# Graph convolutions whose products read fixed line buffers, and attention whose scores are summed on VectorE

**Profiler page.** How to read it: one execution, slowest core, us unless ns; L and a number is a source line. 1 busy time by engine, 2 the same in 40 slices (tenths; PEclk the granted TensorE clock), 3 DMA queues, 4 the chain that set the end, 5 groups by cost and what they waited for, 6 DMA issues and landing times. The chain is left out here.

```text
span 4584.5 us, 48169 instructions
## 1 busy us (share of the span) xinstructions
PE 2787.7 (61%) x12639; PEld 2207.7 (48%) x12639; DVE 2125.4 (46%) x3794; ACT 982.0 (21%) x2015; POOL 2600.5 (57%) x2731
## 2 busy tenths in 40 slices
PE   5333434343333333344558899958778888858998
PEld 4333333333333333333447644446666666646665
DVE  8522222224222222224635344457778777764444
ACT  2110111111010101112324322223333333314222
POOL 6577777776777777774520142057777777741000
PEclk9655665556555666566679999978888888876999
DMA  3422122222222222222233365344444454430000
GB/s 105 104 53 53 53 53 53 53 53 72 53 53 53 53 53 53 53 52 94 75 118 105 102 218 195 160 147 139 135 139 140 134 140 140 137 107 21 16 16 24
DMA packets 200817, 409.81 MB, mean 89 GB/s; under 512 B 51763, under 2 KB 125123, under 8 KB 193636
## 3 DMA queue, kind: packets, MB, share of 16 engines
q0 software_dynamic: 102016, 246.46, 19.9%
q1 hardware_dynamic: 84868, 153.14, 9.6%
q10 hardware_dynamic: 13664, 6.91, 0.6%
HBM read 305.56 MB, written 104.44 MB: 89 GB/s over the span
## 5 line engine op out<-in xcount | busy, mean ns | idle before, releaser
L640 POOL DMA_INDIRECT ring<-t_gcn,idx x1564 | 1480.5, 947 | 531.8 <-issue 475.9
L697 PE MATMUL psum<-ring,big 128*128 x3328 | 752.4, 417 | 1244.5 <-SPq L648 1228.8
L697 PEld LDWEIGHTS psum<-ring,big 128*128 128x128 f32 x3328 | 700.3, 320 | 1296.5 <-issue 1296.5
L1521 POOL DMA_INDIRECT xs_ring<-t_msg,idx x832 | 799.5, 961 | 380.7 <-issue 253.3
L719 DVE TENSOR_TENSOR big<-big,psum 128x1024 f32 x208 | 254.0, 1221 | 1453.0 <-PE psum L697 1452.2
L667 ACT COPY psum<-zero_sum 128x1024 f32<-128x1024 f32 x208 | 211.0, 1015 | 1765.1 <-DVE big L719 1747.7
L1644 PE MATMUL psum<-xs_ring,a_hot 128*128 128x264 f32 x1456 | 405.8, 439 | 0.0
L1644 PEld LDWEIGHTS psum<-xs_ring,a_hot 128*128 128x128 f32 x1456 | 329.4, 226 | 74.5
L1409 PE MATMUL psum<-big,a_xnt 128*128 128x512 f32 x784 | 355.3, 596 | 0.5 <-ACT a_xnt L1381 0.5
L1314 POOL DMA_INDIRECT a_back<-t_y,m_addr x98 | 98.2, 1002 | 438.2 <-POOLq L1118 279.4
L217 DVE TENSOR_TENSOR big<-dloc,psum 128x1024 f32<-128x1024 f32 x208 | 252.2, 1213 | 6.4 <-PEq L622 3.8
(11 more groups left out here) (407 smaller groups left out, 4245.9 us busy)
## 6 DMA issues: line engine op xcount, KB each, us to landing
t_msg<-a_rows SPq DMA_DIRECT2D x49, 1056.0 KB, 4.0
a_near<-t_near SPq DMA_DIRECT2D x52, 512.0 KB, 4.3
ring<-t_gcn,idx POOLq DMA_INDIRECT x1564, 2.5
m_xin<-t_tok SPq DMA_DIRECT2D x105, 128.0 KB, 2.1
t_y<-m_yb SPq DMA_DIRECT2D x105, 128.0 KB, 2.0
xs_ring<-t_msg,idx POOLq DMA_INDIRECT x832
xs_ring<-in_x SPq DMA_DIRECT2D x7, 896.0 KB, 11.2
t_xs<-xs_ring SPq DMA_DIRECT2D x7, 896.0 KB, 6.4
```

Of the source, the lines that this page charges most:

```text
L640: g.indirect_dma_start(out=ring[:, p % HALF_RING * 8 + j, :], out_offset=None, in_=t_gcn[conv], in_offset=bass.IndirectOffsetOnAxis(ap=idx ...
L697: m = t.matmul(sums(q)[:, to[j], :], hot[q % 2][:, j, :], ring[:, at[j], :], start=False, stop=j == 7, skip_group_check=True)
L1521: g.indirect_dma_start(out=ring[:, slot, :, :].rearrange("p h c -> p (h c)"), out_offset=None, in_=t_msg, in_offset=bass.IndirectOffsetOnA ...
```

**Old kernel.**

| what | value |
|---|---|
| measured time, median | 4577.95 us |
| the profiled execution: own time / span | 4586.33 us / 4584.5 us |
| busy: TensorE, VectorE, ScalarE, GpSimd | 61%, 46%, 21%, 57% of the span |
| first to last fetch of the convolutions (L640) | starts 146.1 to 2120.4 us |
| first to last fetch of the attention (L1521) | starts 3005.3 to 4057.2 us |
| in 400 to 600 us (a convolution): TensorE, VectorE, ScalarE, GpSimd | 76.73, 49.37, 21.32, 151.29 us busy of 200 |
| in 3400 to 3600 us (the attention): the same | 159.59, 158.23, 65.01, 151.63 us busy of 200 |

**Computes.**

```python
# gcn_conv, called twice with edges plus one self loop per node
msg = h[s] * norm[:, None]
out = jax.ops.segment_sum(msg, d, num_segments=num_nodes) + b
...
# attention: 8 edge types, 8 heads of 32
h_src, h_dst = h_all[edge_type, src], h_all[edge_type, dst]
scores = einsum('ehd,hd->eh', h_src, attn_src) + einsum('ehd,hd->eh', h_dst, attn_dst)
scores = jnp.where(scores > 0, scores, 0.2 * scores)
amax = jnp.maximum(segment_max(scores, dst), 0.0)
w = jnp.exp(scores - amax[dst])
w = w / (segment_sum(w, dst) + 1e-12)[dst]
out = segment_sum(h_src * w[..., None], dst)
```

**Modification.** In both convolutions ScalarE copies the 8 ring slots of a group into one of three line buffers; TensorE reads hot and line at fixed places and writes 8 sums side by side, each with `start=True`, so nothing is cleared before. VectorE adds the 8 sums one by one to the node tiles that registers name. A half of the ring is free when ScalarE has copied it.

In the attention VectorE adds the two terms of the scores (TensorE summed them through the identity before) and takes the leaky maximum ahead of one transpose; the transposed scores are copied by ScalarE. The difference to the segment maximum, and the -1 of the rescale factor, are VectorE's too, and TensorE loses the second product of each pair. ScalarE copies 8 node tiles of `sdst` per half block into `laid`, which TensorE reads at fixed places.

```diff
 # convolutions, ScalarE
-                            a.copy(sums(q), zero_sum[:, 0:1].unsqueeze(2).to_broadcast([P, GROUP, HID])).then_inc(s_clear.sem, 1)
...
+                            if q >= LINES:
+                                a.wait_ge(s_used.sem, s_used.base + GROUP * (q - LINES + 1))
+                            a.wait_ge(s_c.sem, s_c.base + landed + 1)
+                            for j in range(GROUP):
+                                m = a.copy(line[q % LINES][:, j, :], ring[:, at[j], :])
+                            m.then_inc(s_moved.sem, GROUP)
 # TensorE
-                                m = t.matmul(sums(q)[:, to[j], :], hot[q % 2][:, j, :], ring[:, at[j], :],
-                                             start=False, stop=j == 7, skip_group_check=True)
...
+                            t.wait_ge(s_moved.sem, s_moved.base + GROUP * (q + 1))
+                            for j in range(GROUP):
+                                m = t.matmul(sums(q)[:, j, :], hot[q % 2][:, j, :], line[q % LINES][:, j, :], start=True, stop=True)
                             m.then_inc(s_used.sem, 8)
 # VectorE
-                            v.tensor_tensor(nodes_at, nodes_at, sums(q), ALU.add).then_inc(s_added.sem, 1)
...
+                            for j in range(GROUP):
+                                node = acc[:, v.snap(node_of[j], donate=True, min_val=0, max_val=NT - 1), :]
+                                if q + j:
+                                    v.wait_ge(s_added.sem, s_added.base + GROUP * q + j)
+                                v.tensor_tensor(node, node, sums(q)[:, j, :], ALU.add).then_inc(s_added.sem, 1)
 # attention, ScalarE: after Abs and Relu of each half block
+                            node_of = [a.alloc_register(f"a_anode{q}_{j}") for j in range(8)]
+                            a.load(node_of, nrow[0:1, q * 8:q * 8 + 8])
+                            for j in range(8):
+                                m = a.copy(laid[h][:, j, :], sdst[:, a.snap(node_of[j], donate=True, min_val=0, max_val=NT - 1), :])
+                            m.then_inc(s_upright.sem, 1)
...
-                                a.copy(plain[:], ps[1][:, 0:P]).then_inc(s_plain.sem, 1)
+                                a.copy(scoret[:], ps[1][:, 0:P]).then_inc(s_turned.sem, 1)
 # TensorE
-                                t.matmul(ps[0][:, 0:P], scoret[:], ident[:], start=True, stop=False)
-                                t.matmul(ps[0][:, 0:P], seg[1][:], less[:], start=False, stop=True).then_inc(s_cross.sem, 1)
+                                t.transpose(ps[0][:, 0:P], scoret[:], ident[:]).then_inc(s_cross.sem, 1)
...
-                                t.matmul(ps[1][:, 0:P], ring[:, slots(k), :, HD].rearrange("p j h -> p (j h)"), ident[:], start=True, stop=False)
-                                t.matmul(ps[1][:, 0:P], edst[k % 2][:].rearrange("p j h -> p (j h)"), ident[:],
-                                         start=False, stop=True).then_inc(s_cross.sem, 1)
+                                t.wait_ge(s_chain.sem, chain(k, "score"))
+                                t.transpose(ps[1][:, 0:P], score_of[:].rearrange("p j h -> p (j h)"), ident[:]).then_inc(s_cross.sem, 1)
...
-                                t.wait_ge(s_fade.sem, s_fade.base + k + 1)
+                                t.wait_ge(s_chain.sem, chain(k, "less"))
                                 t.wait_ge(s_hot.sem, s_hot.base + 2 * k + 1)
-                                t.matmul(ps[7][:, P:P + HEADS], hot[k % 2][0:1, 0, :], fade[:], start=True, stop=False)
-                                t.matmul(ps[7][:, P:P + HEADS], hot[k % 2][0:1, 0, :], minus[:], start=False, stop=True)
+                                t.matmul(ps[7][:, P:P + HEADS], hot[k % 2][0:1, 0, :], fade[:], start=True, stop=True)
 # VectorE: score
-                            v.wait_ge(s_plain.sem, s_plain.base + n + 1)
...
-                            v.scalar_tensor_tensor(scoret[:], ps[1][:, 0:P], 0.2, plain[:], ALU.mult, ALU.max).then_inc(s_chain.sem, 1)
+                            for h in range(2):
+                                half = 2 * (n % RB) + h
+                                v.wait_ge(s_row[half].sem, s_row[half].base + 128 * (n // RB + 1))
...
+                            v.tensor_tensor(edst[n % 2][:], edst[n % 2][:], ring[:, slots(n), :, HD], ALU.add).then_inc(s_chain.sem, 1)
...
+                            v.scalar_tensor_tensor(score_of[:], edst[n % 2][:], 0.2, edst[n % 2][:], ALU.mult, ALU.max).then_inc(s_chain.sem, 1)
 # VectorE: within_steps, whole_segments, and lessen after build(2 * k + 1)
-                            v.wait_ge(s_chain.sem, chain(n, "score"))
+                            v.wait_ge(s_turned.sem, s_turned.base + n + 1)
...
+                            v.tensor_tensor(scoret[:], scoret[:], seg[1][:], ALU.subtract).then_inc(s_whole.sem, 1)
...
+                        def lessen(n):
+                            v.wait_ge(s_fade.sem, s_fade.base + n + 1)
+                            v.tensor_scalar(fade[:], fade[:], -1.0, None, ALU.add).then_inc(s_chain.sem, 1)
```

More of the change, by code:

```diff
@@ L45 @@
 GROUP = 8
+LINES = 3
 PAD_DST = 1 << 20
@@ L189, in gnn_ffn_kernel @@
         s_used = sig("s_used")
-        s_clear = sig("s_clear")
+        s_moved = sig("s_moved")
         s_hot = sig("s_hot")
@@ L199, in _ @@
             def _(v):
-                for s in (s_pool, s_dve, s_act, s_pe, s_stage, s_used, s_clear, s_hot, s_added, s_a, s_b, s_c, s_d, s_e, s_f):
+                for s in (s_pool, s_dve, s_act, s_pe, s_stage, s_used, s_moved, s_hot, s_added, s_a, s_b, s_c, s_d, s_e, s_f):
                     s.lift(v)
@@ L222, in gnn_ffn_kernel @@
             acc = big[:, 0:NT * HID].rearrange("p (n f) -> p n f", f=HID)
-            wide_acc = big[:, 0:(NT + GROUP - 1) * HID].rearrange("p (n f) -> p n f", f=HID)
-            hot_at = (NT + GROUP - 1) * HID
+            hot_at = NT * HID
             hot = [big[:, hot_at + k * 8 * P:hot_at + (k + 1) * 8 * P].rearrange("p (s e) -> p s e", e=P) for k in range(2)]
@@ L623, in gnn_ffn_kernel @@
                     ring = sb(f"ring{conv}", [P, RING, HID], F32, cv)
+                    line = [sb(f"line{conv}_{k}", [P, GROUP, HID], F32, cv) for k in range(LINES)]
                     def sums(q):
@@ L636, in _ @@
                                 g.reg_alu(freed_at, freed_to, 0, ALU.max)
-                                g.wait_ge(s_used.sem, s_used.base + g.snap(freed_at, min_val=0, max_val=STEPS))
+                                g.wait_ge(s_moved.sem, s_moved.base + g.snap(freed_at, min_val=0, max_val=STEPS))
                                 g.nop(nofuse=True)
@@ L664, in _ @@
                         for q in range(2 * TURNS):
-                            if q >= 2:
-                                a.wait_ge(s_added.sem, s_added.base + q - 1)
-                            a.copy(sums(q), zero_sum[:, 0:1].unsqueeze(2).to_broadcast([P, GROUP, HID])).then_inc(s_clear.sem, 1)
+                            half_of = a.alloc_register(f"half{conv}_{q}")
+                            half_at = a.alloc_register(f"half_at{conv}_{q}")
+                            slot_of = [a.alloc_register(f"slot{conv}_{q}_{j}") for j in range(GROUP)]
+                            a.load([half_of], fetch[0:1, q:q + 1])
+                            a.reg_alu(half_at, half_of, 0, ALU.max)
+                            landed = a.snap(half_at, donate=True, min_val=0, max_val=HALVES - 1)
+                            a.load(slot_of, slot[0:1, q * GROUP:(q + 1) * GROUP])
+                            at = [a.snap(r, donate=True, min_val=0, max_val=RING - 1) for r in slot_of]
+                            if q >= LINES:
[4 more added lines that the diff above has]
+                            m.then_inc(s_moved.sem, GROUP)
                             if conv == 0:
@@ L670, in _ @@
                                     a.dma_start(t_same8[:, :, q, :], t_same.rearrange("(b j) e -> b j e", j=SBS)).then_inc(s_same.sem, 16)
-                                if q >= HALVES + 2:
-                                    store(q - 2)
+                                if q >= HALVES + 3:
+                                    store(q - 3)
                         if conv == 0:
+                            store(2 * TURNS - 3)
                             store(2 * TURNS - 2)
@@ L680, in _ @@
                     def _(t):
[L681 to L684, removed]
                         for q in range(2 * TURNS):
[L686 to L693, removed]
-                            t.wait_ge(s_hot.sem, s_hot.base + q + 1)
-                            t.wait_ge(s_c.sem, s_c.base + landed + 1)
-                            for j in range(8):
-                                m = t.matmul(sums(q)[:, to[j], :], hot[q % 2][:, j, :], ring[:, at[j], :],
-                                             start=False, stop=j == 7, skip_group_check=True)
+                            t.wait_ge(s_hot.sem, s_hot.base + q + 1)
```

(77 more changed lines are left out.)

10 lines of the change are left out of this document (3 added, 7 removed).

**Forecast.** GpSimd's fetches were taken to bound both stages, with the attention's loop outgrowing them after the change. 4578 + 8 (convolutions' ends) + 39 (attention) = 4625 us, range 4584 to 4675; slower 0.78, same 0.16, faster 0.06.

**After the run.** The kernel now needs 0.91% more time.

The kernel took 4619.08 us (median of 6 runs, 4617.99 to 4621.14) against 4578.03 us before: 41 us slower, ratio 1.0091, 95% interval [1.0078, 1.0104]. The profiled execution after took 4620.13 us, its span 4618.3 us. The profiled execution of the kernel before was 8.4 us above its median, so the two traces lie only 33.8 us apart (4584.5 and 4618.3 us), and a difference of their rows can be some us too small.

What follows compares the result with a forecast made beforehand.

Steps and rivals of the forecast that it cites:

- an earlier release of the ring is worth nothing: Convolutions: fetches take 10.0 us per 8, against some 5 us of VectorE's new work and 3 us of ScalarE's per group.
- Only the ends of the convolutions grow, 8 us: Behind the second convolution's last fetch, copies and single adds cost about 4 us; the first convolution loses the same.
- The attention's slack is thin and the loop outgrows the fetches: Attention: weighing ended only about 0.3 us before the fetched rows released TensorE; the loop exceeds 16 fetches, 20.25 us.
- VectorE gains about 0.7 us of work: Attention loop: a score add, a subtraction and a small add on VectorE, about 0.7 us an iteration.
- The turn of the scores through TensorE and ScalarE stalls VectorE about 1.1 us: Attention loop: the turn, 1.1 us, stalls VectorE in place of its earlier wait of 1.97 us.
- ScalarE's copies hold up the fade: Attention loop: 8 copies, about 1.3 us, between ScalarE's second Relu and the fade stall VectorE about 1 us.
- The subtraction and the small add on VectorE lengthen the loop: Attention loop: both operations counted, with the score add, in VectorE's added work of about 0.7 us.
- GpSimd would wait for free slots: Attention: with the loop at 21.0 us, 0.75 us over the fetches, GpSimd would wait for free ring slots.
- the attention's loss: Attention: 0.75 us over the fetches in each of 52 iterations, 39 us.
- The predicted 21.0 us: Attention: the loop's own estimated period, 0.75 us over the 20.25 us of 16 fetches.
- the old wait of 1.97 us: Attention, kernel before: VectorE's wait in one iteration, which the 1.1 us turn of the scores was to replace.
- the forecast of 47 us: Whole kernel: 8 us from the convolutions' ends and 39 us from the attention, added to 4578 us.

Runs made afterwards that it cites:

- a second trace: The whole change again, unedited, timed beside the score sum alone against the kernel before: 4619.24 us, ratio 1.0089 [1.0072, 1.0106].

**Why the prediction was right, and where its steps were not.**

The main cause is the score sum in VectorE's list. The attention's loop was bound by 16 fetches of GpSimd, 20.25 us, and with the change a mean iteration lasts 20.70 us: 22.9 us over 51 iterations. With the score sum alone put back on TensorE the kernel took 4589.6 us, 10.0 us over the kernel before, which is what the convolutions' part costs by itself (10.2 us). With the score sum as the attention's only change it took 26.8 us more than before, 16.6 of them the attention's. ScalarE's copies of the node tiles are the second cause, and only beside the score sum: without them the whole change cost 24.2 us in place of 41.

- **Both stages of the kernel before are bound by GpSimd's fetches, and an earlier release of the ring is worth nothing: right.** In the convolutions the fetches and their gaps cost the same as before, and freeing slots by ScalarE's copies moved no fetch forward.
- **Only the ends of the convolutions grow, 8 us: right.** Their part alone cost 10.2 us (ratio 1.0022 [1.0012, 1.0031]). The two ends were priced alike and are not: the second convolution starts 7.1 us later, as eight adds of 3.29 us replaced one of 1.21 us three times in VectorE's tail, and the second end grew by 2.8 us (10.2 to 13.0 us between its last fetch and the next stage). The Trainium skill, "VectorE: DVE Perf Modes", section "The TRN2 errata — SBUF-src ops pay a fixed extra latency per instruction", says that one large tile pays an instruction's fixed cost once and many small ones pay it each; the trace agrees as far as the adds themselves go, 2.3 us of busy time for 1.21 us with the same elements, and the other 1.0 us lies in the gaps between them.
- **The attention's slack is thin and the loop outgrows the fetches: right.** VectorE had waited 118.1 us for the scores in the stage, but in the iteration that the prediction read its weighing (the fetched rows times their weights) ended only 0.4 us before the fetched rows released TensorE; over the stage that distance swung between -0.4 and 1.3 us, with a median of 0.6. After the change VectorE waited for fetched rows twice only.
- **VectorE gains about 0.7 us of work: right.** Over the 51 iterations its busy time went from 810.4 to 843.4 us, 0.65 us each.
- **The turn of the scores through TensorE and ScalarE stalls VectorE about 1.1 us: right,** 1.0 us an iteration, 51.7 us in all. What the prediction passed over is the other side of it: the messages follow the turned scores in TensorE's list, and start 0.24 us behind VectorE's first scan, where they had started 0.7 to 0.8 us ahead of it. VectorE's wait for their sums went from 46.2 to 88.0 us, 0.82 us an iteration. No run put the messages ahead of the turn, so how much of the longer loop is this order's, and how much the added work's, is not shown.
- **ScalarE's copies hold up the fade (the exponential behind the rescale factor), and VectorE must stall about 1 us: the wait is there, its size and its price are wrong.** By the prediction's own rows it comes to some 0.5 us: ScalarE's operation ahead of the copies ended 1.06 us before VectorE was done building, and 1.3 us of copies and 0.30 us of the fade itself come behind it. Measured were 14.3 us in all, 0.28 us an iteration, and 1.1 us without the copies. Nor did the wait lengthen an iteration: four in a row with some 0.3 us of it and twelve in a row with none lasted 20.4 to 20.6 us alike. What the copies did cost were long iterations: with the copies put back as before, the mean went from 20.70 to 20.49 us, 10.8 us over 51 on one chip, of which about 9 were iterations whose first half of the messages ran almost wholly at the low clock, 5.72 to 5.84 us instead of 4.3. Why the copies bring these iterations about was not isolated.
- **The subtraction and the small add on VectorE lengthen the loop: not shown.** Without them, and without the copies, iterations lasted 20.48 us; with them 20.49.
- **GpSimd would wait for free slots: only in part.** It waited 15.7 us, in 17 waits, and 27.2 us in a second trace; the rest of the lag stayed in the ring and drained after the last fetch.

So the attention's loss was predicted at 39 us, 0.75 us an iteration over the fetches. Measured are 22.9 us between the two traces, 0.45 us an iteration, and about 31 us by the times (41 less the convolutions' 10.2). The predicted 21.0 us are, by their terms, the 20.25 less the old wait of 1.97 us, with 0.7 us of work, 1.1 for the turn and 1 for the fade, about 21.1 us. The fade is priced 0.7 us too high there, and the longer wait for the messages, 0.82 us, is left out. That the forecast of 47 us came so near the measured 41 is therefore partly luck: two errors of nearly one size met. The attention's part alone cost 24.8 us, so that some 6 us of the whole lie in neither part's measured cost (24.8 + 10.2 = 35.0 us); that stays open.

**What to carry to other kernels.**

Before work moves to another engine in a loop bound by transfers, read how long before the transfer that engine is ready, not how long it idles: VectorE idled 2 us an iteration here, but its last piece of work ended 0.6 us before the rows came, in the median, and at times behind them. A sum moved from TensorE into VectorE's list also moves what stands behind it in TensorE's list; follow the products that wait behind the moved step, here the messages. Splitting a wide add into eight cost nothing measurable here while the fetches bound the stage, and 2.1 us a time in the tail where VectorE's list set the time.

**What the runs showed of the hardware that was not expected.**

Three kernels with different work on VectorE and ScalarE settled at nearly the same iteration: 20.48 us with the score sum alone, 20.49 us with VectorE's subtraction and small add besides, and mostly 20.4 to 20.6 us ahead of the long iterations of the whole change, which adds ScalarE's copies. What differed was the first half of a block's messages on TensorE: about 4.55, 4.5 and 4.3 us for the same 14 products. Rows of the three, in that order:

```profile
3429.77 4.55 PE L1642 MATMUL psum<-xs_ring,a_hot 128*128 128x264 f32 x14
```

```profile
3430.90 4.43 PE L1638 MATMUL psum<-xs_ring,a_hot 128*128 128x264 f32 x14
```

```profile
3454.48 4.34 PE L1641 MATMUL psum<-xs_ring,a_hot 128*128 128x264 f32 x14
```

In the kernel before, where the fetches set the pace, the same half climbed from 3.80 to 5.41 us over about ten iterations and fell back, again and again, without harm:

```profile
3457.18 5.26 PE L1644 MATMUL psum<-xs_ring,a_hot 128*128 128x264 f32 x14
...
3477.19 3.80 PE L1644 MATMUL psum<-xs_ring,a_hot 128*128 128x264 f32 x14
```

The granted clock over 2 us that begin 0.8 us behind the first of the 14 products shows where the difference comes from (stretch, its length, TensorE's busy us (products), clock, DMA share, GB/s):

```profile
3458.00:3460.00 2.00, 2.00 (x6) 0.50 0.43 101
3478.00:3480.00 2.00, 2.00 (x10) 0.94 0.38 91
```

So the moment at which the clock rises is not a fixed distance behind the first product: at the same place in the two halves it was 0.50 (1.2 GHz) and 0.94, mostly 2.4 GHz. The Trainium skill, "TensorE: Matmul & The Clock Gate", section "What's actually happening", says that what the clock gate goes by is "free-running" and isn't restarted by the kernel, so that the moment of the rise varies; the durations from 3.80 to 5.41 us agree that it varies, and no run here shows by what.

In a loop that waits for those products, what VectorE saves can come back as a longer stretch at 1.2 GHz. That would be how the two small operations, and a fade's wait of 0.34 us, could be free. This reading fits the rows, and no run set the clock's rise apart from the loop.
